# Norms of a pipelined four-layer network computed with tokens on partitions, and linear attention from the tokens' product matrix

### Which function is being tuned?

```python
# layer 1, on the group-normed image: cosine similarity in a 7x7 window, and a layer norm
n = jnp.linalg.norm(x_flat, axis=-1, keepdims=True)
x_n = x_flat / jnp.maximum(n, NORM_EPS)
...                                       # window similarities of x_n, top 8, softmax, agg
x_ln = (x_flat - mu) / jnp.sqrt(var + LN_EPS) * ln_w + ln_b
enhanced = agg + x_ln
# layers 2 and 3: every block takes the layer norm of the tokens
t = t + _L2_attn_ref(_ln_t(t), ...)       # linear, FFT over tokens, mix, inverse FFT, linear
t = t + _L2_ffn_ref(_ln_t(t), ...)        # two linears in fp8 / fp16
t = t + _L3_attn_ref(_ln_t(t), ...)       # attention without softmax, 6 heads of 16:
    # attn = (q @ k.T) * D**-0.5 ; y = attn @ v ; y @ Wff + bff
t = t + _L3_ffn_ref(_ln_t(t), ...)
# _ln_t(v) = (v - mean(v, -1)) / sqrt(var(v, -1) + 1e-5)
```

### What does the change do?

Every layer norm and the row norm are computed with tokens on partitions: TensorE turns the tile (8 transposes of 98 tokens, or 7 of 112), VectorE takes mean and variance of every token with `bn_stats` and `bn_aggr`, ScalarE takes the inverse root of a few columns, VectorE and ScalarE scale half of the tiles each, TensorE turns back, and ScalarE or VectorE moves the result out. The group-normed tile shares one set of statistics for its layer norm and its row norm. The linear attention forms the 97x97 matrix X X^T of the normed tokens with a row of ones, and gets the product of values and keys as Wv^T (X X^T) Wk. The constants `ones`, `mean` and `centre` are gone, and GpSimd does none of the layer norms' last products. The order of steps in the queues is moved to match.

```diff
 # TensorE
-                    def centre(tag, src):
-                        product(PD, cst["centre"][:], src).then_inc(ready[tag + "_centred"], 1)
-                    def variance(tag):
-                        pe.wait_ge(ready[tag + "_squared"], 2)
-                        product(PD, cst["mean"][:], sq2[:]).then_inc(ready[tag + "_var"], 1)
+                    def turn_tokens(p, src, tag):
+                        for t in range(8):
+                            m = pe.transpose(p[0:KT, t // 4, (t % 4) * C:(t % 4 + 1) * C], src[:, t * KT:(t + 1) * KT],
+                                             cst["ident"][0:C, 0:C])
+                        m.then_inc(ready[tag + "_turned"], 1)
+                    def turn_back(p, src, ts, tag):
+                        for t in ts:
+                            m = pe.transpose(p[0:C, t // 4, (t % 4) * KT:(t % 4 + 1) * KT], src[:, t, 0:C],
+                                             cst["ident"][0:KT, 0:KT])
+                        m.then_inc(ready[tag + "_back"], 1)
...
                         elif k == 7:
-                            variance("la")
-                        elif k in (8, 9):
-                            keys_values(k - 8)
-                        elif k == 10:
-                            pe.wait_ge(ready["kvT"], 2)
-                            for t in range(8):
-                                m = pe.matmul(PD[0:C, 0, 0:C], kvT[:, t, C:2 * C], kvT[:, t, 0:C], start=(t == 0), stop=(t == 7))
-                            m.then_inc(ready["kv_sum"], 1)
+                            pe.wait_ge(ready["la_scaled"], 1)
+                            pe.wait_ge(ready["la_scaled_act"], 1)
+                            for t in range(8):
+                                m = pe.matmul(PD[0:C + 1, 0, 0:C + 1], xt2[:, t, :], xt2[:, t, :], start=(t == 0), stop=(t == 7))
+                            m.then_inc(ready["gram"], 1)
+                            turn_back(PD, xt2, range(4, 8), "la")
+                        elif k == 8:
+                            pe.wait_ge(ready["gram_kept"], 1)
+                            turn_back(PD, xt2, range(4), "la")
+                        elif k == 9:
+                            pe.wait_ge(ready["la_normed"], 1)
+                            pe.matmul(PD[0:C + 1, 1, 0:C], gram, cst["w_kv"][:, 0:C], start=True, stop=True)\
+                              .then_inc(ready["gram_k"], 1)
+                        elif k == 10:
+                            pe.wait_ge(ready["la_normed"], 2)
+                            pe.wait_ge(ready["gram_k_kept"], 1)
+                            pe.matmul(PD[0:C, 0, 0:C], cst["w_kv"][:, C:2 * C], gram_k, start=True, stop=True)\
+                              .then_inc(ready["kv_sum"], 1)
...
                         m.then_inc(ready["v_turned"], 1)
-                        product(PB, cst["centre"][:], v[:]).then_inc(ready["ln_centred"], 1)
-                    conv(38)
-                    if b:
-                        pe.wait_ge(ready["v_squared"], 1)
-                        pe.wait_ge(ready["vT"], 1)
-                        product(PC, cst["ones"][:], sq[:]).then_inc(ready["norm2"], 1)
-                        pe.wait_ge(ready["ln_squared"], 1)
-                        pe.wait_ge(ready["norm2_kept"], 1)
-                        product(PC, cst["mean"][:], ln_t[:]).then_inc(ready["ln_var"], 1)
-                    rest(2)
-                    conv(42)
+                    conv(42)
+                    if b:
+                        pe.wait_ge(ready["xn_t"], 1)
+                        turn_rows(xn_t, "xn")
+                    rest(2)
                     if b:
-                        pe.wait_ge(ready["xn"], 1)
-                        pe.wait_ge(ready["ln_rstd"], 1)
+                        pe.wait_ge(ready["xn"], 2)
+                        pe.wait_ge(ready["vT"], 2)
                         for t in range(NT):
+                            if t == 2:
+                                pe.wait_ge(ready["xln_t"], 1)
+                                turn_rows(xln_t, "xln")
...
+                    rest(6)
                     if b:
                         for n in (0, 1):
                             pe.wait_ge(ready["l1_relu"], n + 1)
                             m = product(PC, cst["l1_w2"][:, n, :], hs[:, n, :], start=(n == 0), stop=(n == 1))
                         m.then_inc(ready["l1_y"], 1)
-                    rest(6)
+                    conv(74)
+                    rest(7)
                     if b:
                         pe.wait_ge(ready["l1_out"], 1)
-                        product(PB, cst["centre"][:], xa[:]).then_inc(ready["fn_centred"], 1)
-                    rest(7)
-                    if b:
-                        pe.wait_ge(ready["fn_squared"], 1)
-                        product(PC, cst["mean"][:], sq[:]).then_inc(ready["fn_var"], 1)
-                    conv(74)
+                        turn_tokens(PC, xa[:], "fn")
+                    conv(78)
                     rest(8)
+                    rest(9)
+                    if b:
+                        pe.wait_ge(ready["fn_scaled"], 1)
+                        pe.wait_ge(ready["fn_scaled_act"], 1)
+                        turn_back(PB, xt, range(8), "fn")
+                    rest(10)
+                    conv(82)
+                    rest(11)
 # VectorE, for each of the four layer norms
+                        for t in range(8):
+                            m = dve.bn_stats(stats[0:KT, t, :], p[0:KT, t // 4, (t % 4) * C:(t % 4 + 1) * C])
+                        m.then_inc(ready[tag + "_step"], 1)
+                        dve.wait_ge(ready[tag + "_step"], 1)
+                        for t in range(8):
+                            m = dve.bn_aggr(moments[0:KT, t, :], stats[0:KT, t, :])
+                        m.then_inc(ready[tag + "_step"], 1)
...
+                        dve.wait_ge(ready[tag + "_rstd"], 2)
+                        dve.scalar_tensor_tensor(nm, moments[0:KT, :, 0], -1.0, r, ALU.mult, ALU.mult).then_inc(ready[tag + "_step"], 1)
+                        dve.wait_ge(ready[tag + "_step"], 3)
+                        for t in range(4):
+                            m = dve.tensor_scalar(to[:, t, 0:C], p[0:KT, 0, t * C:(t + 1) * C], r[:, t:t + 1], nm[:, t:t + 1],
+                                                  ALU.mult, ALU.add)
+                        m.then_inc(ready[tag + "_scaled"], 1)
 # VectorE, row norm: 7 bn_stats, 7 bn_aggr and six small steps on [112, 7], then
+                        dve.tensor_tensor(xn_t, vT[:], rsb[:, 0:NT, 0:1].to_broadcast([TT, NT, C]), ALU.mult).then_inc(ready["xn_t"], 1)
                     mix_projections()
-                        dve.tensor_scalar(halves(rn[:]), pair(PC), 1e-24, None, ALU.max).then_inc(ready["norm2_kept"], 1)
-                        dve.tensor_tensor(v[:], v[:], rn[:], ALU.mult).then_inc(ready["xn"], 1)
-                        dve.tensor_tensor(normed, pair(PB), halves(sq[:]), ALU.mult).then_inc(ready["ln_out"], 1)
+                        dve.wait_ge(ready["xn_back"], 1)
+                        dve.tensor_copy(v[:, 4 * TT:T], PB[0:C, 1, 0:T - 4 * TT]).then_inc(ready["xn"], 1)
 # ScalarE, for each of the four layer norms
-                        A(halves(sq2[:]), pair(PD), ACT.Square).then_inc(ready[tag + "_squared"], 1)
-                        A(halves(cen[:]), pair(PD), ACT.Identity).then_inc(ready[tag + "_squared"], 1)
-                        A(halves(to), src, ACT.Ln, bias=eps[0:C, :]).then_inc(ready[tag + "_rstd"], 1)
+                        A(to, src, ACT.Ln, bias=eps5[0:src.shape[0], :]).then_inc(ready[tag + "_rstd"], 1)   # [98, 8]
                         act.wait_ge(ready[tag + "_rstd"], 1)
                         A(to, to, ACT.Exp, scale=-0.5).then_inc(ready[tag + "_rstd"], 1)
+                        for t in range(4, 8):
+                            m = A(to[:, t, 0:C], p[0:KT, 1, (t - 4) * C:(t - 3) * C], ACT.Identity, scale=r[:, t:t + 1], bias=nm[:, t:t + 1])
+                        m.then_inc(ready[tag + "_scaled_act"], 1)
 # GpSimd
-                    def norm(tag, to, **how):
-                        gp.tensor_tensor(to, cen[:], rn2[:], ALU.mult, **how).then_inc(ready[tag + "_normed"], 1)
+                        for t in range(NT):
+                            m = gp.tensor_scalar(xln_t[:, t, :], vT[:, t, :], rsb[:, t, 1:2], nmb[:, t:t + 1], ALU.mult, ALU.add)
+                        m.then_inc(ready["xln_t"], 1)
```

More of the change, by code:

```diff
@@ L127, in build @@
         rn_room = sb("rn", [128, T])
-        sq, rn = sq_room[0:C, :], rn_room[0:C, :]
+        stb = sb("stb", [TT, 8, 6])
+        mvb = sb("mvb", [TT, 8, 2])
+        rsb = sb("rsb", [TT, 8, 2])
+        nmb = sb("nmb", [TT, 8])
+        xn_t = sq_room[0:TT, 0:NT * C].rearrange("p (t c) -> p t c", t=NT)
+        xln_t = rn_room[0:TT, 0:NT * C].rearrange("p (t c) -> p t c", t=NT)
+        xt = sq_room[0:KT, 0:8 * C].rearrange("p (t c) -> p t c", t=8)
         ln_t = sb("ln_t", [C, T])
```

(115 more changed lines are left out.)

141 lines of the change are left out of this document (62 added, 79 removed).

### What did one profiled run look like?

The page is one execution under the profiler, slowest core; times in us unless marked ns, Lnnn a source line. Parts: engine busy times, 40 slices in busy tenths (PEclk is TensorE's granted clock), DMA queues, the critical chain, the costliest instruction groups (busy, mean ns, idle before and its releaser), DMA issues. The chain is left out here.

```text
span 8899.9 us, 120831 instructions
## 1 busy us (share of the span) xinstructions
PE 7741.1 (87%) x46336; PEld 4717.5 (53%) x46336; DVE 3563.2 (40%) x6949; ACT 3963.8 (45%) x7691; POOL 2960.7 (33%) x2830
## 2 busy tenths in 40 slices
PE   5888888898888888988988889888888888888886
PEld 3555555555555555555555555555555555555553
DVE  2344344344443443443444434434434344344342
ACT  2444444444444444444444444444444444444443
POOL 3333333333333333333333333333333333333330
PEclk9999999999999999999999999999999999999997
DMA  4222212222222122222222221221222222212210
GB/s 84 57 42 51 55 40 56 45 48 56 44 49 57 37 57 52 42 57 44 49 56 44 49 57 38 56 54 41 57 44 48 58 44 50 55 40 57 52 39 5
DMA packets 767137, 437.09 MB, mean 49 GB/s; under 512 B 376129, under 2 KB 754259, under 8 KB 766892
## 3 DMA queue, kind: packets, MB, share of 16 engines
q1 hardware_dynamic: 767090, 436.47, 24.3%
HBM read 25.12 MB, written 19.27 MB: 5 GB/s over the span
## 5 line engine op out<-in xcount | busy, mean ns | idle before, releaser
L1258 POOL TENSOR_TENSOR wmat<-c_diag,kerg 128x320 f32<-128x320 f32 x2304 | 2186.0, 975 | 2222.1 <-PE PA L439 2183.9
L439 PE MATMUL PA<-hR,wmat 128*64 128x196 f32 x23040 | 2391.9, 358 | 481.6 <-PEq L1302 441.8
L439 PEld LDWEIGHTS PA<-hR,wmat 128*64 128x64 f32 x23040 | 1679.5, 147 | 1224.4 <-issue 881.5
L1267 POOL TENSOR_TENSOR xq<-xl,sq 96x784 fp8e5<-96x784 f32 x128 | 245.5, 1918 | 1900.6 <-ACT sq L832 1900.6
L779 ACT ACTIVATE accR<-PA 128x392 f32<-128x392 f32 x576 | 284.5, 494 | 1180.5 <-PE PA L439 1170.5
L622 PE MATMUL PC<-v 96*112 96x308 f32 (+2 forms) x896 | 398.8, 547 | 155.0 <-DVE big L1138 154.1
L798 ACT ACTIVATE accC<-accC,bn 128x784 f32<-128x784 f32 (+1 forms) x320 | 333.0, 1046 | 298.5 <-PEq L1302 298.4
L468 PE MATMUL PA<-xcur,c_exp_w 96*128 96x392 f32 x1024 | 413.5, 517 | 60.2 <-ACT h1p L785 60.0
L499 PE MATMUL PB<-accC,wps 128*96 128x448 f32 (+3 forms) x1280 | 464.9, 504 | 0.0
L837 ACT ACTIVATE room<-PD 128x784 f16<-128x784 f32 x384 | 315.4, 821 | 280.2 <-PE PD L412 280.2
L749 PE MATMUL PB<-c_idft,sq 99*96 99x393 f32 (+1 forms) x1024 | 434.5, 575 | 0.6 <-ACT sq L979 0.6
(11 more groups left out here) (203 smaller groups left out, 12280.1 us busy)
## 6 DMA issues: line engine op xcount, KB each, us to landing
hR<-h1p SPq DMA_DIRECT2D x1024, 212.0 KB, 4.8
accC<-accR SPq DMA_DIRECT2D x512, 196.0 KB, 3.4
hR<-h1x SPq DMA_DIRECT2D x512, 53.0 KB, 2.0
kerg<-kernp SPq DMA_DIRECT2D x512, 50.0 KB, 2.3
xcur<-in_x SPq DMA_DIRECT2D x64, 294.0 KB, 3.5
out_dram<-xw SPq DMA_DIRECT2D x64, 294.0 KB, 2.6
accC<-accR SPq DMA_DIRECT2D x128, 98.0 KB, 2.6
c_dft<-in_dft SPq DMA_DIRECT2D x1, 1215.8 KB
```

What stands on the lines that cost most here:

```text
L439: ins = pe.matmul(PA[64 * t:64 * t + 64, bank("C", q), p % 2 * CW:(p % 2 + 1) * CW], wmat[:, p % WSLOTS, t, dx].rearrange("p c r -> p (c r ...
L1258: m = gp.tensor_tensor(wmat[:, p % WSLOTS, t], cst["diag"][:].unsqueeze(1).unsqueeze(3).to_broadcast([128, K5, GC, ROUT]), taps.unsqueeze( ...
```

### How long did it take before?

| what | value |
|---|---|
| median of three runs | 8907.61 us (8873.25 to 8919.64) |
| profiled execution, its own time | 8901.72 us, span 8899.9 us |
| TensorE matmul busy | 7741.1 us (87%), 46336 instructions |
| VectorE busy | 3563.2 us (40%), 6949 instructions |
| ScalarE busy | 3963.8 us (45%), 7691 instructions |
| GpSimd busy | 2960.7 us (33%), 2830 instructions |
| granted TensorE clock, mean | 0.93 |
| passes with all three stages | 62; each stage runs 64 times |

### What was expected?

The prediction took TensorE, busy 87% of the span, to bound the kernel: 8907 us less 740 us of saved TensorE work plus 333 us of net waits gave 8500 us, with 8300 to 8690 eight times in ten.

### Faster or slower?

The edit cost 6.0% of the run time.

The changed kernel takes 9451.41 us (median of four, 9409.72 to 9597.58) against 8913.62 us for the kernel before: a ratio of 1.060, 95% interval 1.0564 to 1.0636. Measured again later beside other kernels it took 9467.87 us, ratio 1.0654 (1.0622 to 1.0686). The forecast was 8500 us; the kernel became 6% slower, not 4.6% faster.

The account below looks back on a forecast made before the run.

Parts of the forecast that it names:

- the products and the keys and values that go: TensorE work removed per pass: eleven constant products 17.4 us, keys and values 3.1, their sum over tokens 1.6; together 22.1 us.
- The chain of one layer norm: Sixteen short VectorE statistics instructions and four scalings in a row before the turn back, put at 4 to 5 us.
- The sum: Forecast total: 8907 us, less 740 us of TensorE work saved, plus 333 us of net waits, giving 8500 us.
- The added work: New TensorE work per pass: 78 transposes 8.3 us, token product matrix 1.6 us, two small matmuls 0.6 us; together 10.5 us.
- The saving: TensorE work removed less work added: 11.6 us a pass, 740 us in all.
- The net waits: New TensorE waits less those that go: 5.2 us a pass, 333 us in all.
- New waits of 7.5 us: TensorE waits per pass expected from the norms' short VectorE chains and the row norm's copy, mostly covered by convolution steps.
- 2.3 us of waits that go: Two TensorE waits per pass expected to vanish: 1.15 us at the row norm and as much at the keys.
- The prediction's way to the other side: Uncovered VectorE and ScalarE chains stall TensorE over 3 us per norm; 15 us new waits, about 8980 us; slower given 0.05.
- The wait of the row norm: Second half of the row norm's copy queues behind the mixing of the projections, four instructions, some 3.3 us.

### Why was the prediction wrong?

**The main cause.** The products that were removed had been doing two things besides arithmetic: they covered the latency of VectorE and ScalarE, and with them in its queue TensorE ran the rest of the pass at a higher clock. The change took them out and put long chains of short VectorE and ScalarE instructions in. TensorE saved 490 us of its own work, but waits 537 us more, and the instructions that both kernels share cost 575 us more at the lower clock (mean 0.848 instead of 0.93). With the statistics of the four layer norms left out, and TensorE's instructions exactly the same, the kernel took 8981 us instead of 9468: of the 486 us between the profiles 260 were waits and 226 TensorE's busy time. The rest of the 575 us no run takes apart in full; one full product put back into the queue cost nothing, though it is 156 us of TensorE's time, which shows that part of the rest hangs on the products themselves.

**What was right.** TensorE bounds the kernel, and the products and the keys and values that go were forecast at 22.1 us a pass; they were 1384.3/64 = 21.6. The chain of one layer norm was put at 4 to 5 us, and it is. VectorE's timeline in the changed kernel, from the turned tile of the third layer's norm on:

```profile
4163.98 1.42 DVE L1102 BATCH_NORM_STATS2 stb<-PC 98x6 f32<-98x96 f32 x8 [5.43 <-PE PC L516]
4165.43 0.64 DVE L1106 BATCH_NORM_AGGREGATE mvb<-stb 98x2 f32<-98x6 f32 x8
4166.68 0.17 DVE L1112 SCALAR_TENSOR_TENSOR nmb<-mvb,rsb 98x8 f32<-98x8 f32 x1 [0.61 <-ACT rsb L850]
4166.89 1.24 DVE L1115 TENSOR_SCALAR sq<-PC,rsb,nmb 98x96 f32<-98x96 f32 x4
```

and TensorE, which turns it back:

```profile
4168.43 1.10 PE L523 MATMUL PB<-c_ident,sq 98*96 98x98 f32 x8 [2.37 <-ACT sq L856]
```

4.45 us pass from the first statistics instruction to the turn back, and TensorE stands for 2.37 of them.

**The step that failed most: a us of TensorE work was priced the same wherever it stands.** The sum subtracted 11.6 us of work a pass and left the price of all other work as it was. There was no term for the clock. It is the largest of the missing ones: 575.4/64 = 9.0 us a pass, on instructions that the change does not touch. The profile before did show that the clock falls in this kernel, 0.93 in the mean, and that the price depends on it.

**The added work was mis-sized.** Its transposes and small matmuls were put at 10.5 us a pass from transposes that run at the full clock; they take 893.9/64 = 14.0. The first turn of the pass costs 0.172 us an instruction and not 0.107, as its clock is mostly at half. The saving is 7.7 us a pass instead of 11.6.

**The net waits were put at 5.2 us a pass and are 537.5/64 = 8.4.** New waits of 7.5 us and 2.3 us of waits that go were forecast; 15.0 came and 6.6 went. New waits were looked for only inside the norms. Two of the larger ones lie behind other work. VectorE reaches the router's logits after the attention norm's statistics and scaling, 2.6 us (165.9/64); with that step put first the kernel took 9327 us instead of 9468. The other is for the mixed spectrum, 3.6 us (231.8/64), which TensorE reached before with three more pieces of work in between. With four convolution steps put back behind the transform the kernel took 9383 us: that wait fell to 2.7 us (170.8/64), and one of 1.8 us (116.1/64) came ahead of the transform. The prediction's way to the other side, the chains covered by nothing and about 15 us of new waits, is what the profile shows in size (854.9/64 = 13.4 us in six waits, and 1.6 more at the start of the pass), though only 7.1 us of it stand inside the norms. It was named and given too small a chance, and it gave only 8980 us, as the clock was missing there too. One of the six waits, 0.9 us (55.6/64), is for GpSimd, which in the changed kernel still scales the tokens of the group-normed tile's layer norm.

**The wait of the row norm** was forecast as a queue behind the mixing of the projections. That copy does make TensorE wait (156.0/64 = 2.4 us), but that only takes the place of an equal wait which the similarities had before (154.1 us).

**What stays open.** With the statistics gone the clock is still only 0.867. Part of it is a fall 9 to 19 us into the pass, where TensorE waits for nothing: with one full product put back ahead of the first short transposes of the pass it lasted 3.4 us instead of 10.2, and 156 us of thrown-away work cost no time. But the same transposes, put in the place of one product in the kernel before, brought no fall there. The fall came only in passes where the clock had returned to 2.4 GHz 5.2 us after the start or later, 52 of 62 in the changed kernel and 3 of 62 in the kernel before; why most passes of the changed kernel are of that kind was not tried. The kernel before with only that turn exchanged became 1.5% slower, and of that the profile explains about half.

### What carries over to other kernels?

When TensorE's queue is the limit but holds many dependent steps, its products are also the cover for the other engines' latency: before one replaces two long products by two short turns, count what stands between each producer and its consumer afterwards, and also who else waits in the queue that gets the new work. Then price the remaining work at the clock that it will run at, taking the same instruction from a stretch at either level, as the saving is lost if the shorter work leaves the clock at half. The order of the queues comes first: one three-instruction step put ahead of the statistics gave back 1.4 points of the 6.5, 9327 us instead of 9468.

### What did the runs show of the hardware that was not expected?

A fall of the clock without any wait: in the changed kernel TensorE is busy 19.47 of 19.5 us from the start of the convolution on, and the clock is at 0.5 for the last 7 us. Adding one full product of 784 columns ahead of the short transposes shortened the fall from 10.2 to 3.4 us.

A wait is no fixed price. With 260 us of waits gone behind the statistics 226 us of busy time went too; with four convolution steps moved forward in the kernel before, a wait for the attention's last matrix grew from 0.8 to 2.2 us a pass and the clock stayed at 0.94; and with the router's step put first 158 us of waits went and brought 141 us. The stretch behind the longest of the changed kernel's new waits, that for the mixed spectrum, shows the dear kind (3.5 us in which TensorE stands idle, then 13 us at a mean clock of 0.61):

```profile
4191.10:4194.60 3.50, 0.01 (x1) 0.01 (x1) 3.46 (x6) 1.57 (x4) 2.47 (x2) 1.00 0.00 0
4194.60:4207.60 13.00, 12.73 (x55) 8.73 (x56) 5.30 (x24) 5.42 (x13) 0.00 (x0) 0.61 0.05 15
```

Small VectorE instructions are not always small. Three steps of the row norm on seven columns took 0.77 to 0.84 us in the mean; the fastest of the first was 0.17:

```profile
L1195 DVE TENSOR_SCALAR mvb<-mvb 112x7 f32<-112x7 f32 x64 | 53.7, 839 | 2.2
L1190 DVE TENSOR_SCALAR nmb<-mvb 112x7 f32<-112x7 f32 x64 | 52.3, 818 | 2.2
...
L1193 DVE TENSOR_TENSOR mvb<-stb,mvb 112x7 f32<-112x7 f32 x64 | 49.0, 766 | 2.2
```

In the pass that was read GpSimd was building convolution matrices in the same microseconds, instructions of 0.99 us each; but two more steps of the same kind between them took 0.16 us each beside the same work. The same is seen on the mixed spectrum, first without and then with GpSimd at work:

```profile
4184.21 0.57 DVE L1283 TENSOR_TENSOR big<-big 96x393 f32<-96x393 f32 x1 [4.80 <-ACT big L997]
...
4189.49 1.22 DVE L1283 TENSOR_TENSOR big<-big 96x393 f32<-96x393 f32 x1 [3.19 <-ACT big L997]
```

The Trainium skill, "GPSIMD Engine Reference", section 1. Specifications, says that GpSimd's interfaces to SBUF are shared with VectorE and that VectorE's instructions with two SBUF inputs contend with it. That agrees with the 1.22 against 0.57 us, as both inputs lie in SBUF there. No run isolates either case.
